# Router row transposes moved from the head to the middle of a 16-head turn, logits one turn later, TensorE's turn loops extended

## The diff under test

The transpose of the router's rows moves in TensorE's turn from before the scores to after the weighted sum, and ScalarE's copy of it from the start of its turn to behind the copy of the attention rows' transpose. The logits are computed a turn after their transpose (has_rows and has_logits are now one turn apart), so choice, ranks, table and send come one or two turns later, and the slots and counts of ysb follow. The dummy transposes that keep the looped body uniform start two turns earlier (RT0 = 2). TensorE's first loop covers turns 4 to 29 in place of 4 to 27, its second turns 35 to 62 in place of 36 to 59.

```diff
--- before.py
+++ after.py
@@ -46,8 +46,9 @@
 SKIP = 1e6
 OUTS = 4
 RK = (G + 1) * E
-VAR_AT, POW_AT, ROW_AT, RT_AT, PICK_AT, RANK_AT, TABLE_AT, SEND_AT = 7, 8, 9, 10, 13, 14, 14, 15
-RT0 = 4
+VAR_AT, POW_AT, ROW_AT, RT_AT, PICK_AT, RANK_AT, TABLE_AT, SEND_AT = 7, 8, 9, 10, 14, 16, 16, 17
+RT0 = 2
+LAST4, FIRST5, LAST5 = TILES - 2, 3, TILES - 1
 ROUTED = SEND_AT + TILES
 LOADS = 2
 GU, DN, BG, BD = 0, 2 * FC * P, 3 * FC * P, 3 * FC * P + 2 * FC
@@ -377,18 +378,17 @@
                 before(c)
                 slot(0, c, None)
             before(FIRST)
-            with eng.Fori(0, (LAST - FIRST) // 2) as t:
+            with eng.Fori(0, ((LAST4 if looped else LAST) - FIRST) // 2) as t:
                 for c in range(FIRST, FIRST + 2):
                     slot(t, c, 0)
-            for c in range(LAST, TILES + FIRST):
+            for c in range(LAST4 if looped else LAST, TILES + (FIRST5 if looped else FIRST)):
                 before(c)
                 slot(0, c, None)
             if looped:
-                before(TILES + FIRST)
-                with eng.Fori(TILES // 2, TILES // 2 + (LAST - FIRST) // 2, G // 2) as t:
-                    for c in range(FIRST, FIRST + G):
+                with eng.Fori(TILES // 2, TILES // 2 + (LAST5 - FIRST5) // 2, G // 2) as t:
+                    for c in range(FIRST5, FIRST5 + G):
                         slot(t, c, 1)
-            for c in range(TILES + (LAST if looped else FIRST), TILES + ROUTED):
+            for c in range(TILES + (LAST5 if looped else FIRST), TILES + ROUTED):
                 before(c)
                 slot(0, c, None)
 
@@ -400,15 +400,22 @@
 
             return n - first if 0 <= n - first < TILES else None
 
+        def has_rows(n):
+            return RT0 <= n < RT_AT + TILES
+
         def has_logits(n):
-            return RT0 <= n < RT_AT + TILES
+            return RT0 < n <= RT_AT + TILES
 
         def has_ranks(n):
             return RT0 < n <= RANK_AT + G * (GROUPS - 1) and (n - RANK_AT) % G == 0
 
         def y_slot(c):
 
-            return (c + 2) % 4 if c >= TILES else c % 2
+            return (c + 1) % (4 if c >= TILES else 2)
+
+        def y_count(u):
+
+            return u - 2 - (1 if u > TILES + RT_AT + TILES else 0)
 
         def y_cols(n, with_y):
 
@@ -806,9 +813,6 @@
 
             def router_rows(n):
 
-                if has_logits(n):
-                    act.wait_ge(f_rt, n - RT0 + 1)
-                    nc.scalar.activation(xTr[n % 2][:, :], A_ps[:, 3 * P:4 * P], ID).then_inc(f_xT, 1)
                 g = group_at(n, TABLE_AT)
                 if g is not None:
                     act.wait_ge(f_vec, g + 1)
@@ -832,15 +836,23 @@
                                                    scale=rstd6[:, tile:tile + 1])
                     ins.then_inc(f_rb, 1)
 
+            def router_turned(n):
+
+                if has_rows(n):
+                    act.wait_ge(f_rt, n - RT0 + 1)
+                    nc.scalar.activation(xTr[n % 2][:, :], A_ps[:, 3 * P:4 * P], ID).then_inc(f_xT, 1)
+
             def projected(t, c, k):
 
                 u, n = 2 * t + c, c - TILES
                 with_y, routed = alive(k, c - 3), k is None and (has_logits(n) or has_ranks(n))
                 if with_y or routed:
                     lo, hi = y_cols(n, with_y) if k is None else (0, C)
-                    act.wait_ge(d_y, u - 2)
+                    act.wait_ge(d_y, y_count(u))
                     if alive(k, c - 5):
                         act.wait_ge(d_upd, u - 4)
+                    if k is None and n > PICK_AT and (n - PICK_AT) % G == 1:
+                        act.wait_ge(f_m, 2 * ((n - RT0 - 1) // G + 1))
                     nc.scalar.activation(ysb[:, y_slot(c), lo:hi], O_ps[:, 2 * P + lo:2 * P + hi], ID).then_inc(d_ys, 1)
 
             def act_turn(t, c, k):
@@ -855,6 +867,8 @@
                     else:
                         nc.scalar.activation(xg[s][:, :, 1:KX], A_ps[:, 0:P].rearrange("p (b q) -> p b q", b=2),
                                              ID).then_inc(d_xT, 1)
+                if k is None:
+                    router_turned(c - TILES)
                 if alive(k, c - 1):
                     exponential(u, c, k, 0)
                 projected(t, c, k)
@@ -1241,7 +1255,7 @@
                 link(v.reciprocal(r_rc[:, :], r_z[:, :]))
                 v.tensor_tensor(rb[b][:, :, :, C + 1], r_k[:, :, :], spread(r_rc[:, :], 2), MUL)
                 n = RANK_AT + G * g
-                dve.wait_ge(d_ys, TILES + n - 2)
+                dve.wait_ge(d_ys, y_count(TILES + n))
                 ranked = ysb[:, y_slot(TILES + n), C + E:C + E + RK]
                 link(v.tensor_tensor(r_d[:, :, :], ranked[:, 0:G * E].rearrange("p (j e) -> p j e", e=E),
                                      carry[:, :].unsqueeze(1).to_broadcast([P, G, E]), ADD))
@@ -1260,7 +1274,7 @@
                     at = slice(g * G, (g + 1) * G)
                     dve.wait_ge(f_pow, g + 1)
                     v.scalar_tensor_tensor(nb6[:, at], mean6[:, at], -1.0, rstd6[:, at], MUL, MUL).then_inc(f_nb, 1)
-                if RT0 < n < PICK_AT and (n - PICK_AT) % G == 0:
+                if RT0 <= n < PICK_AT and (n - PICK_AT) % G == 0:
                     dve.wait_ge(d_ys, TILES + n - 2)
                     v.memset(r_m[:, :, :], 0.0).then_inc(f_m, 2)
                 g = group_at(n, PICK_AT)
@@ -1621,12 +1635,12 @@
 
             def router_logits(t, c, k):
                 u = 2 * t + c
-                pe.wait_ge(f_xT, u - TILES - RT0 + 1)
-                return mm(O_ps[:, 3 * P:3 * P + E], xTr[c % 2][:, :], wr6[:, :], start=True, stop=True)
+                pe.wait_ge(f_xT, u - TILES - RT0)
+                return mm(O_ps[:, 3 * P:3 * P + E], xTr[(c - 1) % 2][:, :], wr6[:, :], start=True, stop=True)
 
             def router_ranks(t, c, k):
                 n2 = t + (c - TILES) // 2
-                pe.wait_ge(f_m, n2 - 1)
+                pe.wait_ge(f_m, n2)
                 at = O_ps[:, 3 * P + E:3 * P + E + RK]
                 m = r_m[:, :, :].rearrange("p j e -> p (j e)")
                 mm(at[:, 0:G * E], upper[:, :], m, start=True, stop=False, skip_group_check=True)
@@ -1639,40 +1653,40 @@
 
             def pe_turn(t, c, k):
                 u = 2 * t + c
-                turned = in_stage5(k, c, has_logits) if k != 1 else True
-                if turned:
-                    router_rows_turned(t, c, k)
+                turned, picked = [k == 1 or in_stage5(k, c, when) for when in (has_rows, has_logits)]
                 if alive(k, c):
                     scores(u, c, k)
                 if alive(k, c - 2):
                     weighted(u, c, k)
+                if turned:
+                    router_rows_turned(t, c, k)
                 if alive(k, c + 1):
                     s, at = (c + 1) % 2, stage_of(k, c + 1)
                     keys = KEYS[at]
                     pe.wait_ge(d_normed, u + 2)
                     if alive(k, c - 1):
                         pe.wait_ge(d_v, u)
-                    if turned:
-                        pe.wait_ge(f_xT, u - TILES - RT0 + 1)
                     nc.tensor.transpose(A_ps[:, 0:P], xn[s][:, 0, :], ident_ap).then_inc(d_turned, 1)
                 if alive(k, c - 1):
                     turned_logits(u, c, k, 0)
                 ranked = (c - RANK_AT) % G == 0 if k == 1 else k is None and has_ranks(c - TILES)
                 if alive(k, c - 3):
                     pe.wait_ge(d_on, u - 2)
-                if alive(k, c - 3) or turned or ranked:
+                if alive(k, c - 3) or picked or ranked:
                     if not alive(k, c - 2):
-                        pe.wait_ge(d_ys, u - 3)
+                        pe.wait_ge(d_ys, y_count(u) - 1)
                     if alive(k, c - 3):
                         ins = mm(O_ps[:, 2 * P:2 * P + C], oT4[(c - 3) % 2][:, :], (wo4, wo5)[stage_of(k, c - 3)][:, :],
                                  start=True, stop=True)
-                    if turned:
+                    if picked:
                         ins = router_logits(t, c, k)
                     if ranked:
                         ins = router_ranks(t, c, k)
                     ins.then_inc(d_y, 1)
                 if alive(k, c + 1):
                     pe.wait_ge(d_xT, u + 2)
+                    if turned:
+                        pe.wait_ge(f_xT, u - TILES - RT0 + 1)
                     if at == 0:
                         pe.wait_ge(d_ctx[s], 16 * (t + (c + 1) // 2 + 1))
                         mm(A_ps[:, P:P + 2 * keys], wk4[:, :], ctxT_s[s][:, :], start=True, stop=True)
```

## The program it belongs to

```python
def _L1_attn_ref(x, global_token, qkv_w, proj_w, proj_b):
    xg = jnp.concatenate([g, x], axis=1)                  # 1 + 64 tokens, 16 heads of 8
...
    attn = jax.nn.softmax(attn, axis=-1)
    out = jnp.einsum('bhqk,bhkd->bhqd', attn, v)
...
    return out @ proj_w.T + proj_b

def _L1_ffn_ref(x, router_w, gate_w, gate_b, up_w, up_b, down_w, down_b):
    router_logits = xf @ router_w.T
    probs = jax.nn.softmax(router_logits, axis=-1)
    topv, topi = jax.lax.top_k(probs, TOP_K)
...
    h = jax.nn.silu(g) * u
    expert_out = jnp.einsum('nef,efd->ned', h, down_w) + down_b
    y = jnp.einsum('ne,ned->nd', probs, expert_out)
...
x = x + _L1_attn_ref(_layernorm(x, axis=-1), L1_attn_global_token, ...)
x = x + _L1_ffn_ref(_layernorm(x, axis=-1), L1_ffn_router_w, ...)
```

## The kernel as it stood

| what | before |
|---|---|
| time, median of 3 | 1051.56 us (1049.25 to 1052.07) |
| profiled execution, own time | 1048.23 us |
| its span | 1046.4 us |
| TensorE matmul busy | 879.2 us (84%) |
| VectorE busy | 738.0 us (71%) |
| ScalarE busy | 501.4 us (48%) |
| GpSimd busy | 489.0 us (47%) |
| window 700 to 780 us (self attention), TensorE busy of 80 us | 77.60 us, clock 1.00 |
| window 860 to 885 us (drain), TensorE busy of 25 us | 8.43 us, clock 0.51 |
| the 64 indirect stores of L650, median of one | 959 ns, 732.0 to 898.6 us |

### Its profile

How to read it: one execution, slowest core, us unless ns; L and a number is a source line. 1 busy time by engine, 2 the same in 40 slices (tenths; PEclk the granted TensorE clock), 3 DMA queues, 4 the chain that set the end, 5 groups by cost and what they waited for, 6 DMA issues and landing times.

```text
span 1046.4 us, 39111 instructions
## 1 busy us (share of the span) xinstructions
PE 879.2 (84%) x15591; PEld 742.8 (71%) x15591; DVE 738.0 (71%) x1925; ACT 501.4 (48%) x1390; POOL 489.0 (47%) x643
## 2 busy tenths in 40 slices
PE   1689999869858987999999889999999972399990
PEld 1467777656635766899999788888988861299990
DVE  6879999767875447798888866558777656166664
ACT  1256666544424223555555445466667555144440
POOL 2756666631104042333333534344777547266661
PEclk9589999988959999999999999899999895599995
DMA  7000000008908200000000000000000001488866
GB/s 274 0 2 1 0 0 0 1 1 331 364 2 172 57 0 13 17 12 15 15 15 15 17 4 4 3 0 0 21 20 18 21 21 46 160 229 249 259 178 241
DMA packets 37494, 73.21 MB, mean 70 GB/s; under 512 B 9222, under 2 KB 22911, under 8 KB 37160
## 3 DMA queue, kind: packets, MB, share of 16 engines
q1 hardware_dynamic: 32872, 63.70, 19.7%
q0 software_dynamic: 4544, 8.47, 2.3%
HBM read 43.45 MB, written 33.29 MB: 73 GB/s over the span
## 4 chain that ended last, share of the span: by engine, by line
PE 31%; issue 28%; POOL 22%; DVE 12%; DMA 2%; ACT 2%; POOLq 1%; SPq 0%; DVEq 0%; ACTq 0%
POOL ys L703 6%; POOL xs L650 4%; PE bank L1590 3%; PE quad L1545 3%; PE quad L1447 3%; PE bank L1605 3%; POOL x_sb L685 2%; PE bank L1538 2%; DVE big L1022 2%; POOL x_sb L669 2%; PE bank L1419 2%; PE quad L1568 2%; POOL xn L664 2%; PE quad L1450 2%; POOL rstd L552 1%
## 5 line engine op out<-in xcount | busy, mean ns | idle before, releaser
L676 POOL TENSOR_TENSOR qm<-xT,hm 128x512 f32<-128x512 f32 x64 | 66.6, 1040 | 226.3 <-ACT xT L866 126.1
L1280 DVE TENSOR_REDUCE sm<-quad 128x8 f32<-128x1024 f32 (+1 forms) x128 | 117.1, 956 | 73.7 <-PE quad L1568 73.7
L804 ACT ACTIVATE probsT<-bank 128x512 f32<-128x512 f32 (+1 forms) x256 | 145.8, 595 | 18.5 <-PE bank L1605 18.2
L1605 PE MATMUL bank<-id_sb,big 128*128 128x128 f32 (+1 forms) x1024 | 148.7, 279 | 0.2 <-ACT probsT L804 0.2
L1605 PEld LDWEIGHTS bank<-id_sb,big 128*128 128x128 f32 (+1 forms) x1024 | 118.4, 143 | 3.2 <-issue 0.9
L1185 DVE TENSOR_TENSOR big<-quad,sm 128x1024 f32<-128x1024 f32 (+1 forms) x128 | 116.5, 951 | 0.0
L703 POOL DMA_INDIRECT ys<-ysl,ys_row x78 | 76.5, 980 | 49.8 <-issue 33.1
L1289 DVE RECIPROCAL rd<-bank 128x128 f32<-128x128 f32 x64 | 61.0, 953 | 43.6 <-ACT ysb L844 43.1
L552 POOL TENSOR_TENSOR rstd<-st_v,neg_half 128x8 f32<-128x8 f32 (+1 forms) x12 | 30.4, 2532 | 119.1 <-DVE st_v L939 119.1
L1590 PE MATMUL bank<-probsT,ones 128*32 128x64 f32 (+1 forms) x4096 | 72.9, 220 | 11.2 <-issue 11.2
L1333 DVE SCALAR_TENSOR_TENSOR big<-quad,ctx_sb,big 128x256 f32<-128x256 f32 x78 | 37.7, 484 | 59.0 <-ACT big L902 59.0
(11 more groups left out here) (273 smaller groups left out, 2112.3 us busy)
## 6 DMA issues: line engine op xcount, KB each, us to landing
xs<-rowbuf SPq DMA_DIRECT2D x34, 520.0 KB, 6.7
ctx_sb<-wpack SPq DMA_DIRECT2D x39, 450.0 KB
xr<-xs SPq DMA_DIRECT2D x39, 130.0 KB
ctx_sb<-in_ctx SPq DMA_DIRECT2D x4, 768.0 KB, 8.3
ctxT_s<-in_ctxT SPq DMA_DIRECT2D x32, 96.0 KB, 1.9
x_sb<-in_x SPq DMA_DIRECT2D x4, 512.0 KB, 6.9
ctx_sb<-up_bias SPq DMA_DIRECT2D x4, 512.0 KB, 7.7
feat_T<-ys SPq DMA_DIRECT2D x4, 512.0 KB, 6.6
```

Of the source, the lines that this page charges most:

```text
L676: nc.gpsimd.tensor_tensor(qm[s][:, :, :, :], xT[s][:, 256:384].rearrange("p (b q) -> p b q", b=2).unsqueeze(2).to_broadcast([P, 2, RH, S]) ...
L804: nc.scalar.activation(pT[(c - 1) % 2][0:keys, r * 512:(r + 1) * 512], T_ps[r % 2][0:keys, :], EXP).then_inc(d_pTs, 1)
L1280: v.tensor_reduce(top, scores, AX_X, MAX).then_inc(d_nmx, 1)
L1605: ins = nc.tensor.transpose(T_ps[r % 2][0:keys, m * P:(m + 1) * P], logits[:, m, :], ident_ap)
```

## A guess before measuring

The prediction took TensorE to bound the 16-head stage's turns and GpSimd's stores the end. It summed -8.4 + 0.9 - 2.5 + 5.0 = -5.0 us to 1046.5 us, range 1039 to 1054.

## Measured

New time over old: 1.0685, so slower.

| | before | after |
|---|---|---|
| time, median of 4 runs each | 1051.82 us (1049.25 to 1054.66) | 1123.2 us (1121.32 to 1126.95) |
| ratio to before | | 1.0685, 95% interval 1.0649 to 1.0721 |
| span of the profiled execution | 1046.4 us | 1123.0 us |
| transfers of TensorE's instructions (q8) | 49 | 94 |

The change makes the kernel 71 us slower; 1046.5 us was forecast, in a range of 1039 to 1054 us.

The account below looks back on a forecast made before the run.

Parts of the forecast that it names:

- the one on the loops: TensorE's unrolled turns run into unexplained waits, looped ones hardly; six more turns in loops were to give -2.5 us.
- Its rival: ScalarE's eviction in mid-turn delays the exponentials and eats the head's gain; tail and dummies stay: 1056 us; slower had 0.18.
- a clock drop of 4 us near the loop's start: After an idle stretch near the loop's start, a clock drop can come or go, some 4 us; no chance of its own.
- its bound for a slower time: Time given for the strongest way to a slower kernel, the delayed exponentials: 1056 us; slower had chance 0.18.
- The head of the turn: TensorE, 16-head stage: moving the router's transpose off the wait for the value eviction saves 0.3 us in 28 turns, -8.4 us.
- The price of the two further turns that transpose a dummy: TensorE transposes a dummy in two further turns: about 0.45 us each, +0.9 us.
- The tail: GpSimd after attention has drained: two more tiles, four indirect stores, one each 1.26 us; +5.0 us, all on the path.
- The sum: Whole kernel: head -8.4, dummies +0.9, loops -2.5, tail +5.0 make -5.0 us, so 1046.5 us.

## Looking back

### Why the prediction was wrong: the loop's body lay over one piece of instructions too many and was fetched again at each jump back

**The cause.** The kernel went from 1051.8 to 1123.2 us because TensorE's second turn loop began to fetch its own instructions again on each of its 6 jumps back. The body is 1,637 instructions (1,634 before the change); instructions come in pieces of 256 (12,655 instructions took 49 transfers), and the body lay over 7 pieces before and over 8 after, only because the instructions ahead of it had become fewer: the longer loops had taken 1,152 unrolled ones out. The trace shows 94 transfers in place of 49, although the program shrank to 40.3 pieces. With 128 idle instructions at the head of TensorE's program (waits for a semaphore that is already up), which shift the body back to 7 pieces, and nothing else altered, the changed kernel took 1036.2 us with 40 transfers: 87 us less. The same padding put into the kernel before, without any of the change, made it 1123.6 us. With 256 instructions of padding, a whole piece, the changed kernel was slow again (1127.8 us), and with 128 instructions taken out of the loop's body and no padding it was fast (1029.1 us, about 8 us of it for the work left out).

The arithmetic agrees: 54 extra transfers are 9 for each jump, the number of the 8 pieces of the body and one ahead, and the trace shows 9 in each of the six passes of four turns that hold a jump back. These six passes took 251.4 us together, where the same turns of the padded kernel took 164.1: 87 us more, some 14.5 us per pass. The Trainium skill, Runtime: NRT & Kernel Launch, section Instruction fetch mechanics, gives TensorE a buffer of 2,048 instructions, filled in pieces of 256 (8 pieces), has the next piece fetched while one is executed, and says that a jump to a target outside the current window has to fetch it before going on. If that window is the whole buffer, 7 pieces and one fetched ahead stay, and 8 and one ahead do not; the trace agrees: no transfer in four passes of the loop before, 9 in each pass after. The same section puts the window at 2 pages and says that there is no instruction cache that benefits from spatial locality; here the measurement decides, as a body over 7 pieces was run again and again without one transfer. That it is the size of the buffer that sets the limit at 7 pieces is argued from the page; the runs show the limit itself, and that in two kernels.

**What one jump costs.** In one pass of 41.09 us, where the padded kernel took 26.55, about half of the excess of 14.5 us is waiting for instructions: TensorE was idle for 6.9 us. The other half came through the clock. After the stalls of about 2.2 us the granted clock stood at 0.50, that is 1.2 GHz; in one such stretch it was 0.50 for 6.9 us, and over the whole pass 0.79. Its busy time for the same 787 matmuls was 34.22 us, against 26.51 for 786 in the padded kernel at full clock.

**The step that failed** was the one on the loops. It read that unrolled turns suffer unexplained waits (4.4 us in 67) and looped turns nearly none (1.1 us in 92), and took each turn put into a loop as a gain, 2.5 us in all. The one wait of 1.1 us was not in the loop either: it ends at 819.65 us, in the first unrolled turn behind it. The prediction did not ask why the looped turns had none, nor whether that would survive when the loop moved; the cost of the loop's instructions stood in its sum at nothing, and was 87 us. Its rival, the copy in the middle of the turn delaying the exponentials, was not what happened, a clock drop of 4 us near the loop's start could not have made such a time, and its bound for a slower time, 1056 us, was 67 us too low.

**The head of the turn: right in mechanism, a little too large in size.** The prediction held that the transpose at the head of a turn waits for the value eviction, and that its move would save 0.3 us per turn. In the kernel before TensorE waited 0.2 us ahead of that transpose in 13 turns in a row, 2.8 us in all, and had no other wait in the loop there; in the padded kernel no wait is left. Four turns took 27.84 us before and 26.55 us in the padded kernel, 0.32 us per turn. Later in the loop, when GpSimd's stores run beside it, it was less, 27.8 us before and 27.1 us in the padded kernel; over turns 40 to 59 together the gain was 4.9 us, 0.24 per turn. Why it shrinks was not looked into. ScalarE's copy in the middle delayed nothing: TensorE was busy for 26.51 of the 26.55 us. With the move alone and the loops as before the kernel took 1039.4 us, ratio 0.9898 (0.9863 to 0.9933). So the rival theory, that the new order of the turn costs more than it gives, is false. The price of the two further turns that transpose a dummy, 0.9 us in the forecast, cannot be told apart from other waits: turns 32 to 35 took 27.7 us before and 28.0 us in the padded kernel.

**The tail: right in the stores, too large on the path.** Four more indirect stores at the end were to cost 5.0 us, all on the path. From the first store behind GpSimd's last power (the rstd of the last group of tiles) to the last store it was 26.6 us before and 31.8 us after. But the run of stores also began 3 us earlier, 27.0 us behind the start of the last scores in place of 30.0: in that stretch GpSimd waited four times for the attention's output before (11.2 us), three times in the padded kernel (7.7 us). From the last scores to the last store it was 56.6 us before and 58.8 us both in the changed and in the padded kernel: 2.2 us more, not 5.0.

**The sum, without the refetch: right in sign, too small.** It forecast -5.0 us; the padded kernel was 12.7 us faster than the kernel before on the same chip (1036.17 against 1048.86). One trace of each, with spans 13.7 us apart, shows where. The first scores of turn 32 came 2.3 us earlier. Turns 32 to 62 took 11.9 us less, from the first scores to the last: 4.9 us in turns 40 to 59, 6.2 us in turns 60 to 62, and 0.8 us in the eight turns ahead. Turns 60 to 62 are unrolled in the kernel before and looped in the padded one. In the kernel before one of them had stretched to 11.1 us, with an unexplained wait of 1.1 us and behind it a granted clock of 0.50 for 6.8 us; with the move alone, where they are unrolled too, the three took 22.3 us, against 26.4 before and 20.3 in the padded kernel. The tail took 2.2 us back, and what comes behind the last store, which the change does not touch, was 1.7 us shorter. What part of the whole the longer loops give is not settled: the padded kernel and the move alone lie 3.2 us apart, and their intervals overlap. Nor was the constant between the built program and the chip (14 to 77 instructions, from which placements were fast) measured by itself.

### What to carry to other kernels

For a long hardware loop, count the instructions of its body on TensorE and the pieces of 256 over which it lies; near the limit (here 7 pieces), any edit ahead of the loop can cost more than all it was meant to save, and a few idle instructions ahead of it can win that back. In the profile, look at the transfers of the instruction queue inside the loop: here a sound loop had none, and 9 per pass with waits of 1 to 4 us that no engine causes were a refetch. Before you judge a change as slow, make sure that both kernels have their loops on the same side of that limit: here the move looked like a loss of 71 us and is a gain of about 10.

### What the runs showed of the hardware that was not expected

- A loop body of 1,637 instructions over 7 pieces ran without one instruction transfer in four passes; over 8 pieces it cost 9 transfers in each of six passes with a jump back, and 14.5 us per pass on average.
- The effect repeats with 256 instructions: padding of 0 and 256 instructions was slow (1123.2 and 1127.8 us), 64 and 128 fast (1039.6 and 1036.2 us); those of 64 and 256 are one run each.
- A stall for instructions costs about as much again through the clock: 6.9 us idle and 7.7 us of longer busy time in one pass.
